# A graph layer on one core: the 128 by 128 turn of z moved from TensorE to DMA and VectorE

**Trace summary.** How to read it: one execution, slowest core, us unless ns; L and a number is a source line. 1 busy time by engine, 2 the same in 40 slices (tenths; PEclk the granted TensorE clock), 3 DMA queues, 4 the chain that set the end, 5 groups by cost and what they waited for, 6 DMA issues and landing times.

```text
span 2844.7 us, 50489 instructions
## 1 busy us (share of the span) xinstructions
PE 2784.6 (98%) x14286; PEld 2319.6 (82%) x14286; DVE 2114.2 (74%) x4032; ACT 1427.8 (50%) x2418; POOL 1093.0 (38%) x1197
## 2 busy tenths in 40 slices
PE   7599999999999999999999999999999999999998
PEld 2488888888888888888888888888888888888887
DVE  8677777777777787777777777766666666666665
ACT  9355555555555555555555555544444444444444
POOL 4655545555555555455545555311111111111110
PEclk9799999999999999999999999999999999999999
DMA  5577777777777777777666666644444444444443
GB/s 173 164 244 253 247 247 246 250 249 247 249 251 246 249 246 246 248 247 236 225 207 194 191 193 193 190 134 138 139 132 133 137 138 136 134 132 135 135 135 98
DMA packets 213903, 553.81 MB, mean 195 GB/s; under 512 B 49692, under 2 KB 49945, under 8 KB 213842
## 3 DMA queue, kind: packets, MB, share of 16 engines
q1 hardware_dynamic: 96786, 261.60, 27.9%
q0 software_dynamic: 60096, 138.08, 17.7%
q10 hardware_dynamic: 56976, 153.63, 14.4%
HBM read 411.76 MB, written 254.67 MB: 234 GB/s over the span
## 4 chain that ended last, share of the span: by engine, by line
PE 97%; DVE 1%; DMA 1%; issue 1%; POOL 0%; ACT 0%; DVEq 0%; ACTq 0%; POOLq 0%
PE o_ps L866 39%; PE o_ps L871 19%; PE o_ps L868 19%; PE o_ps L872 10%; PE z_ps L855 9%; PE z_ps L824 1%; DMA chunk_sb<-in_edges_dram,chunk_at 0%; DMA window_sums<-a_t 0%; DVE w_parts L736 0%; DMA g_t<-window_sums,sum_ring 0%; DVE a_t L743 0%; DVE hot_tile L587 0%; DVE guess L658 0%; POOL lim L353 0%; ACT yo_t L525 0%
## 5 line engine op out<-in xcount | busy, mean ns | idle before, releaser
L866 PE MATMUL o_ps<-w_parts,zh_t 128*128 128x512 f32 x4692 | 1511.8, 403 | 0.1
L508 ACT CAST zh_t<-z_ps 128x768 fp32r<-128x768 f32 x391 | 312.9, 800 | 1363.7 <-PE z_ps L855 1363.7
L866 PEld LDWEIGHTS o_ps<-w_parts,zh_t 128*128 128x128 f32 x4692 | 852.9, 188 | 171.9 <-issue 0.3
L868 PE MATMUL o_ps<-w_parts,zh_t 128*128 128x512 f32 x2346 | 922.5, 393 | 0.0
L411 POOL DMA_INDIRECT g_t<-window_sums,sum_ring x391 | 421.2, 1077 | 1209.1 <-DMA window_sums<-a_t 612.0
L758 DVE TENSOR_TENSOR zl_t<-z_ps,zh_t 128x768 fp32r<-128x768 f32 x391 | 374.3, 957 | 633.5 <-ACT zh_t L508 633.5
L871 PE MATMUL o_ps<-w_parts,zl_t 128*128 128x512 f32 x2346 | 842.2, 395 | 0.0
L872 PE MATMUL o_ps<-w_parts,zl_t 128*128 128x256 f32 x2346 | 657.1, 280 | 0.0
L868 PEld LDWEIGHTS o_ps<-w_parts,zh_t 128*128 128x128 f32 x2346 | 440.5, 188 | 114.2
L871 PEld LDWEIGHTS o_ps<-w_parts,zl_t 128*128 128x128 f32 x2346 | 440.1, 188 | 106.0
L872 PEld LDWEIGHTS o_ps<-w_parts,zl_t 128*128 128x128 f32 x2346 | 441.8, 188 | 17.5
(11 more groups left out here) (101 smaller groups left out, 886.7 us busy)
## 6 DMA issues: line engine op xcount, KB each, us to landing
x_t<-in_x_dram SPq DMA_DIRECT2D x343, 384.0 KB
out_dram<-yo_t ACTq DMA_DIRECT2D x343, 384.0 KB
window_sums<-a_t SPq DMA_DIRECT2D x256, 384.0 KB, 3.2
x_t<-in_x_dram SPq DMA_DIRECT2D x48, 336.0 KB
out_dram<-yo_t ACTq DMA_DIRECT2D x48, 336.0 KB
g_t<-window_sums,sum_ring POOLq DMA_INDIRECT x391
h_t<-in_x_dram,source_ring POOLq DMA_INDIRECT x256
h_w<-source_weight,source_ring POOLq DMA_INDIRECT x256
```

The lines of the kernel that those rows point to most:

```text
L866: nc.tensor.matmul(wide, zh_t[:, k, c, :], part[:, c, 0:WIDE], start=(c == 0 and part is w_hi), stop=False)
L868: nc.tensor.matmul(both, zh_t[:, k, c, :], w_parts[:, c, :, WIDE:D], start=(c == 0), stop=False)
```

**Timings so far.**

| | before |
|---|---|
| time, median of 3 runs | 2846.77 us |
| the profiled execution | 2846.5 us, span 2844.7 us |
| TensorE (PE) busy | 2784.6 us, 98% |
| VectorE (DVE) busy | 2114.2 us, 74% |
| ScalarE (ACT) busy | 1427.8 us, 50% |
| GpSimd (POOL) busy | 1093.0 us, 38% |
| share of PE in the chain that ended last | 97% |
| moved by DMA | 553.81 MB, mean 195 GB/s |

**Reference program.**

```python
src = concatenate([edge_src, arange(n)]); dst = concatenate([edge_dst, arange(n)])   # self loops
deg = segment_sum(ones, dst, n)
norm = rsqrt(deg)[src] * rsqrt(deg)[dst]
h = x @ W                                     # W is 768 x 768
out = segment_sum(h[src] * norm[:, None], dst, n) + b
y = x + out
return (y - mean(y)) / sqrt(var(y) + 1e-5)    # over the 768 features
```

**Patch.** z no longer goes through TensorE. When z of tile t + 2 is made, four DMAs copy it within SBUF into `pieces_t`: DMA q takes columns 192q to 192q + 191 of all 128 partitions and lays them in 32 partitions, four runs of 192 numbers in each. VectorE then turns `pieces_t` in 32 by 32 blocks into PSUM with one instruction. The columns come out in another order, which the reads and writes of z_high and z_low (steps of four numbers) and a matching load of W in four DMAs put right. z is made two tiles ahead instead of one, and windows run 9 ahead instead of 8. The product's columns are split 384 + 384 again in place of 512 + 256: before, the last 256 columns of zh times both parts of W were one matmul of 512 columns, and VectorE needed an extra instruction on 256 columns to add its two halves; both are gone. In a VectorE step turn(t + 1) comes after make_z(t + 2). The start is reordered in the same way.

```diff
-        w_parts = sb("w_parts", [P, KC, 2, D], F32R)
+        w_parts = sb("w_parts", [P, 2, KC, D], F32R)
+        def by_block(rows):
+            return rows.rearrange("p c (j s) -> p s c j", s=PARTS)
...
+            def spread_pieces(t):
+                k = t.slot(2)
+                sp.wait_ge(z_ready, t.n + 1)
+                for q in range(PARTS):
+                    sp.dma_start(pieces_t[q * BLOCK:(q + 1) * BLOCK, k, :].rearrange("j (s c) -> j s c", s=PARTS),
+                                 z_t[:, k, q * PIECE:(q + 1) * PIECE]).then_inc(pieces_in[k], 16)
             def step(t):
+                if (t + 2).exists(TILES):
+                    spread_pieces(t + 2)
+                if (t + 4 - XR).exists(TILES) and (t + 4).exists(TILES):
+                    load_x(t + 4)
                 if (t + SCAN_AHEAD).exists(WINDOWS):
                     store_sums(t + SCAN_AHEAD)
-                if (t + 4 - XR).exists(TILES) and (t + 4).exists(TILES):
-                    load_x(t + 4)
...
-                nc.scalar.copy(zh_t[:, t.slot(2), :, :].rearrange("p c n -> p (c n)"), z_flat[t.slot(2)]
+                nc.scalar.copy(by_block(zh_t[:, t.slot(2), :, :]),
+                               z_flat[t.slot(2)].rearrange("p (s c j) -> p s c j", s=PARTS, c=KC)
                                ).then_inc(zh_ready, 1)
...
+            def turn(t):
+                k = t.slot(2)
+                dve.wait_ge(pieces_in[k], 16 * PARTS * (t.round(2) + 1))
+                at_least(dve, zl_ready, (t - 2).n + 1)
+                dve.transpose(z_flat[k],
+                              pieces_t[:, k, :]).then_inc(zt_ready, 1)
...
-                dve.scalar_tensor_tensor(out=y_t[:, k, WIDE:D], in0=product[:, D:D + REST],
-                                         scalar=inverse[:, bass.ds(t.n, 1)], in1=y_t[:, k, WIDE:D],
-                                         op0=ALU.mult, op1=ALU.add).then_inc(rest_ready, 1)
-                dve.wait_ge(rest_ready, t.n + 1)
...
+                if (t + 2).exists(TILES):
+                    make_z(t + 2)
                 if (t + 1).exists(TILES):
-                    make_z(t + 1)
+                    turn(t + 1)
...
-            def turn(t):
-                pe.wait_ge(z_ready, t.n + 1)
-                at_least(pe, zl_ready, (t - 2).n + 1)
-                for c in range(KC):
-                    ins = nc.tensor.transpose(z_flat[t.slot(2)][:, c * P:(c + 1) * P],
-                                              z_t[:, t.slot(2), c * P:(c + 1) * P], ident[:, :])
-                ins.then_inc(zt_ready, 1)
             def multiply(t):
                 for c in range(KC):
                     for part in (w_hi, w_lo):
-                        nc.tensor.matmul(wide, zh_t[:, k, c, :], part[:, c, 0:WIDE],
-                                         start=(c == 0 and part is w_hi), stop=False)
-                    nc.tensor.matmul(both, zh_t[:, k, c, :], w_parts[:, c, :, WIDE:D], start=(c == 0), stop=False)
+                        for h in range(2):
+                            nc.tensor.matmul(o_ps[k][:, h, 0:HALF], zh_t[:, k, c, :],
+                                             part[:, c, h * HALF:(h + 1) * HALF],
+                                             start=(c == 0 and part is w_hi), stop=False)
```

More of the change, by code:

```diff
@@ L24 @@
 FIRST_READS = (5, 6)
-SCAN_AHEAD = 8
-GATHER_AHEAD = 11
+SCAN_AHEAD = 9
+GATHER_AHEAD = 12
+BLOCK = 32
 WINDOWS = 256
@@ L76, in gnn_kernel @@
     HALF = D // 2
-    WIDE = 512
-    REST = D - WIDE
+    PARTS = P // BLOCK
+    PIECE = D // PARTS
     TILES = -(-NODES // P)
@@ L105, in gnn_kernel @@
         XR, HR, AR, GR, YR, OR = 6, 6, 3, 3, 3, 3
-        w_parts = sb("w_parts", [P, KC, 2, D], F32R)
-        w_hi, w_lo = w_parts[:, :, 0, :], w_parts[:, :, 1, :]
+        w_parts = sb("w_parts", [P, 2, KC, D], F32R)
+        w_hi, w_lo = w_parts[:, 0, :, :], w_parts[:, 1, :, :]
         yo_t = sb("yo_t", [P, YR + OR, D], F32)
@@ L184, in gnn_kernel @@
         z_t = sb("z_t", [P, 2, D], F32)
+        pieces_t = sb("pieces_t", [P, 2, D], F32)
         zh_t = sb("zh_t", [P, 2, KC, P], F32R)
@@ L202, in gnn_kernel @@
         c_rows_t, c_sum = z_t[0:EP, 0, :], z_t[0:EP, 1, :]
[L203 to L206, removed]
+        c_spread_t, c_same_t = pieces_t[0:EP, 0, 0:P], pieces_t[0:EP, 0, P:P + EP]
+        c_earlier, c_below = pieces_t[0:EP, 0, 2 * P:2 * P + EP], pieces_t[0:EP, 0, 3 * P:3 * P + EP]
         z_ps = [pb(f"z_ps{k}", [P, 2, 512]) for k in range(2)]
@@ L241, in gnn_kernel @@
         z_ready, zt_ready, zh_ready, zl_ready = sem("z_ready"), sem("zt_ready"), sem("zh_ready"), sem("zl_ready")
-        rest_ready = sem("rest_ready")
+        pieces_in = [sem(f"pieces_in{k}") for k in range(2)]
         product_ready, y_ready, yb_ready = sem("product_ready"), sem("y_ready"), sem("yb_ready")
@@ L310, in _ @@
             sp.wait_ge(consts, 3)
-            sp.dma_start(w_raw[:, :, :], w.rearrange("(c p) n -> p c n", p=P)).then_inc(w_in, 16)
+            for q in range(PARTS):
+                sp.dma_start(w_raw[q * BLOCK:(q + 1) * BLOCK, :, :],
+                             w[q * PIECE:(q + 1) * PIECE, :].rearrange("(c i) n -> i c n", i=BLOCK)).then_inc(w_in, 16)
             sp.dma_start(bias[:, :], b.partition_broadcast(P)).then_inc(b_in, 16)
@@ L328, in _ @@
                     sp.dma_start(node_sums[bass.ds(r * P, P), :], zeros[:, :]).then_inc(sums_zeroed, 16)
+            def spread_pieces(t):
+                k = t.slot(2)
+                sp.wait_ge(z_ready, t.n + 1)
+                for q in range(PARTS):
+                    sp.dma_start(pieces_t[q * BLOCK:(q + 1) * BLOCK, k, :].rearrange("j (s c) -> j s c", s=PARTS),
+                                 z_t[:, k, q * PIECE:(q + 1) * PIECE]).then_inc(pieces_in[k], 16)
             def step(t):
+                if (t + 2).exists(TILES):
+                    spread_pieces(t + 2)
+                if (t + 4 - XR).exists(TILES) and (t + 4).exists(TILES):
+                    load_x(t + 4)
                 if (t + SCAN_AHEAD).exists(WINDOWS):
                     store_sums(t + SCAN_AHEAD)
-                if (t + 4 - XR).exists(TILES) and (t + 4).exists(TILES):
-                    load_x(t + 4)
-            for k in range(SCAN_AHEAD):
+            for k in range(6):
                 store_sums(Tile(0, k))
-            steps(sp, step, TILES - 5)
+            spread_pieces(Tile(0, 0))
+            for k in range(6, 8):
+                store_sums(Tile(0, k))
+            spread_pieces(Tile(0, 1))
+            store_sums(Tile(0, 8))
+            steps(sp, step, TILES - 3)
         @block.gpsimd
@@ L450, in gather_all @@
             def gather_all(taken):
-                for k in range(HR, SCAN_AHEAD):
+                for k in range(HR, HR + 2):
                     gather_edges(Tile(0, k))
@@ L454, in gather_all @@
                 pool.sem_inc(paced, 1)
-                for k in range(GATHER_AHEAD - SCAN_AHEAD):
-                    gather_sums(Tile(0, k), taken)
-                    gather_edges(Tile(0, SCAN_AHEAD + k))
+                gather_sums(Tile(0, 0), taken)
+                gather_edges(Tile(0, HR + 2))
+                gather_sums(Tile(0, 1), taken)
+                for k in range(HR + 3, GATHER_AHEAD - 1):
+                    gather_edges(Tile(0, k))
+                gather_sums(Tile(0, 2), taken)
+                gather_edges(Tile(0, GATHER_AHEAD - 1))
                 def step(t):
@@ L495, in _ @@
             nc.scalar.activation(degree[:, :], hist_ps, ACT.Copy, bias=1.0).then_inc(degree_ready, 1)
-            act.wait_ge(w_in, 16)
+            act.wait_ge(w_in, 16 * PARTS)
             nc.scalar.copy(w_hi, w_raw[:, :, :]).then_inc(w_hi_ready, 1)
@@ L697, in chunk @@
                 then(dve.tensor_copy(c_dst[:, :], edge_sb[:, bass.ds(c, 1), 1]))
-                dve.tensor_scalar(c_spread_t[:, :], ones[0:EP, 0:P], c_dst[:, 0:1], None, ALU.mult
+                dve.tensor_scalar(c_spread_t, ones[0:EP, 0:P], c_dst[:, 0:1], None, ALU.mult
                                   ).then_inc(c_spread, 1)
                 dve.wait_ge(c_turned, c + 1)
-                dve.tensor_scalar(c_same_t[:, :], o_ps[1][0:EP, 0, 0:EP], c_dst[:, 0:1], None, ALU.is_equal
+                dve.tensor_scalar(c_same_t, o_ps[1][0:EP, 0, 0:EP], c_dst[:, 0:1], None, ALU.is_equal
                                   ).then_inc(c_same, 1)
                 dve.wait_ge(c_same, c + 1)
-                then(dve.tensor_tensor(c_earlier[:, :], c_same_t[:, :], c_below[:, :], ALU.mult))
-                then(dve.tensor_reduce(c_spare[:, :], c_earlier[:, :], AX.X, ALU.max))
+                then(dve.tensor_tensor(c_earlier, c_same_t, c_below, ALU.mult))
+                then(dve.tensor_reduce(c_spare[:, :], c_earlier, AX.X, ALU.max))
                 then(dve.tensor_tensor(c_shift[:, :], c_row[:, :], c_dst[:, :], ALU.subtract))
@@ L723, in _ @@
             with dve.If(taken > 0):
```

(61 more changed lines are left out.)

**Outcome.** New time over old: 1.0558, so slower.

The kernel became slower: 3008.21 us (median of 4 runs, 2996.96 to 3011.5) against 2847.03 us, a ratio of 1.0558 with a 95% interval of 1.0531 to 1.0586.

The account below looks back on a forecast made before the run. TensorE was taken as the bound, with DMA tighter while windows run: 220 us saved by TensorE alone gives about 2625 us, 150 us with DMA's limit 2697 us; 2670 us was placed between, range 2605 to 2820 us.

Parts of the forecast that it names:

- TensorE would need 6.4 us a tile in place of 6.97: TensorE, per tile: six transposes (0.66 us) go, six more matmuls add 0.1 us; 0.57 us less, 220 us over 391 tiles.
- VectorE would come from 5.5 to 6.0 us a tile: VectorE while windows run: loses a 0.48 us instruction, gains a 0.95 us turn, staying just below TensorE.
- DMA would need 6.7 us a tile while windows run: DMA in the window stage: 5.2 us a tile already busy, plus an estimated 1.5 us for the pieces' short runs.
- The sum, 6.7 us, exceeds TensorE's 6.4: Window stage: DMA's 6.7 us limits some 190 tiles until the gathers thin out, so they gain only 0.2 us each.
- strongest way to end slower: Window stage: 768-byte runs cost about 0.1 us, pieces 3.2 us; 8.4 us a tile, about 3000 us; slower had chance 0.14.
- the gain came as forecast: After the gathers thin out: TensorE sets the pace and the other 200 tiles gain 0.55 us each.

**Why the prediction was wrong.**

**TensorE would need 6.4 us a tile in place of 6.97: right, where TensorE is the limit.** After the windows the tile takes 6.36 us. The six transposes went (0.66 us), and six more matmuls for the same columns cost what had been read from the trace, some 17 ns each beside their columns.

**VectorE would come from 5.5 to 6.0 us a tile: too low, and what it missed had no effect.** It took 6.48 us (720.45 us of 900, times 8.10). The turn was sized well (0.99 us against 0.95), but the low part went from 0.96 to 1.58 us because of its step of four numbers. With the columns of the high and the low part in plain order and nothing else changed, the kernel took 3005.93 us, the same.

**DMA would need 6.7 us a tile while windows run: right as a sum of work.** 0.84 of 8.10 us is 6.8, and a copied run of 768 bytes costs 45 ns, 1.43 us a tile, where 1.5 had been estimated.

**"The sum, 6.7 us, exceeds TensorE's 6.4", so 6.7 us was taken as the time of a tile in the window stage: this is the step that failed.** It set the stage by its fullest resource and looked at no wait that crosses steps. The measured tile takes 8.10 us with nothing full. The stage is bound by a round trip: window sum, store to DRAM, gather back, make_z, next window sum, which must close within two steps. Before the change it was hidden under TensorE's 13.9 us for two tiles: make_z had to wait in 6 of 129 steps. After it the round took 16.2 us on average, twice the 8.10, and make_z waited in every second step (56 of 111). Most of the growth, 1.9 of 2.3 us, lies between the issue of the store and the start of the gather; 0.4 us come from the turn, which now stands between make_z and the window sum. How little room there was before is seen in the run without the copies and with the store put back ahead of the load of x: 7.21 us a tile, still bound by the round and still above the 6.97 us from before. So a shorter TensorE had next to nothing to gain in the window stage as long as the round had two steps.

**The main cause of the slowdown is that the store of the window sums lands too late for this round**: from its issue to the start of the gather that waits for it 6.2 us passed on average, 4.4 before. It is shown from both sides. With the windows summed one tile further ahead and nothing else changed, the kernel took 2793.43 us, 215 us less, though it moved the same bytes. With the store issued ahead of the load of x, as it was before, it took 2850.78 us, 157 us less; without the copies of z 2877.46 us; without both 2792.92 us. In the window stage these four took 7.26, 7.47, 7.54 and 7.21 us a tile in place of 8.10. The copies alone, added to the kernel before, cost it 69 us (2916.94 us). So the delay has two sources of like size, the load of x that the diff moved ahead of the store and the copies of z, and they overlap: 157 and 131 us alone, 215 us together.

The Trainium skill, "DMA: Bandwidth & Descriptors", section "Two DMAs through the same engine are not ordered", states that descriptors within one queue of one DMA engine start in order. The runs agree: the load of x, 393 KB on the same queue, delays the store behind it, and issuing it after the store gave 0.63 us a tile.

**The prediction named about 3000 us as its strongest way to end slower, and the 3008 us measured do not confirm it.** It had a copied run of 768 bytes cost about 0.1 us and DMA full at 8.4 us a tile. A run costs 45 ns, and DMA was 0.84 busy. The number met by luck, the mechanism didn't. The price of a run was the only way to slower that the prediction named, and it gave slower a chance of 0.14.

**After the windows the gain came as forecast** (0.61 us a tile, 85 us over some 140 tiles), too little against some 209 us lost in the 185 tiles of the full window stage.

**What to carry to other kernels.**

Before a busy engine is made faster, look for loops that go through memory and back to an engine (store, landing, gather) and compare their round with the steps that they may take; the one just hidden under the engine becomes the limit, and it shows in no busy share. When such a loop exists, the place of its store in the queue matters as much as its bytes: put it ahead of loads that have slack, and if DMA traffic is added, give the loop one more step of lead at the same time. Where nothing is full and the chain alternates between DMA landings and short engine work, suspect such a round, and test it by giving it one more step of lead: here that alone took 215 us off and left the kernel 1.9% faster than the one before.

**What the runs showed of the hardware.**

- A step of four float32 numbers in SBUF costs much: ScalarE's copy of 768 numbers a partition took 1562 ns with it and 799 ns in sequence, VectorE's subtraction 1582 and 954 ns. The Trainium skill, "SBUF — State Buffer", section "Door 1: The DMA port swizzle", says that SBUF has 16-byte lines and that each access that crosses to a new line pays a penalty; a step of four numbers is 16 bytes, and the trace agrees.
- The store of 393 KB to DRAM landed after a median of 3.2 us in the kernel before, 4.4 us with the copies and the load of x ahead of it, and 5.3 us with the windows one tile further ahead as well, where DMA was 0.96 busy in the window stage.
- VectorE turned 768 float32 numbers a partition in 32 by 32 blocks from SBUF into PSUM in 991 ns, near an ordinary instruction on as many (958 to 1018 ns).
- A matmul of 384 columns cost 177 ns where TensorE was never idle (600 us over 3395 of them): 160 ns of columns at 2.4 GHz and 17 ns, about what the kernel before has for its pairs of 512 and 256 columns (0.35 us for 768 columns). The weight loads of 188 to 198 ns did not show.
- In the window stage the granted clock of TensorE was 0.93 on average, stretches at 2.4 GHz and at 1.2 GHz, while it idled 14% of the time; with the windows one tile ahead it was 1.00 with 10% idle. In the round that set the pace TensorE has no part (VectorE waited for a product for 4.6 us in the whole kernel), so nothing shows that this clock made the kernel slower; no run priced it.
